# Feed-forward rows: a row normalised one step sooner, Silu ahead of Abs of x, and a new order of VectorE's step

## The edit

ScalarE normalises tile n+3 instead of n+2 in its step, after the copy of the transposed h; Silu stands ahead of Abs of x; the two copies of x's transposed parts are split, with Abs of h between them. In VectorE's step the maximum over x's blocks and that over h's blocks come directly after the product, the scales and their reciprocal are spread between the two roundings of x, and the output's sum comes after them. The hardware loop covers steps 6 to 23 instead of 6 to 29, and the steps after it are written out.

```diff
--- before.py
+++ after.py
@@ -350,7 +350,7 @@
 
         def row_tiles(n):
 
-            return range(-2, 6), (6, ROWS - 2), range(ROWS - 2, ROWS + 4)
+            return range(-2, 6), (6, ROWS - 8), range(ROWS - 8, ROWS + 4)
 
         def ffn_head(step, *iterations):
 
@@ -859,18 +859,21 @@
                 if isinstance(m, int) and m == 2 * NT - 1:
                     act.wait_ge(rstd2_ready, B)
                     act.wait_ge(mv2_copied, B)
+                wait(act, fxn_ready, m)
                 act.activation(f_xc, x1[:, one(m), :].rearrange("p o e -> p (o e)"), ACT.Identity,
                                bias=neg_mean2[:, one(m)]).then_inc(fxc_ready, 1)
                 act.wait_ge(fxc_ready, m + 1)
                 wait(act, fxy_ready, m - 1)
                 act.activation(f_xn[:, par, :], f_xc, ACT.Copy, scale=rstd2[:, one(m)]).then_inc(fxn_ready, 1)
 
-            def x_parts(m, par):
+            def x_high(m, par):
 
                 act.wait_ge(fxT_ready, m + 1)
                 wait(act, fgu_ready, m - 1)
                 act.activation(f_xqT_high[:, par, :, :], ps_x[:, 0:E].rearrange("p (c t) -> p c t", c=EC),
                                ACT.Copy).then_inc(fxT_taken, 1)
+            def x_low(m, par):
+
                 act.wait_ge(fxlow_made, m + 1)
                 act.activation(f_xqT_low[:, par, :, :], ps_x[:, 0:E].rearrange("p (c t) -> p c t", c=EC),
                                ACT.Copy).then_inc(fxlow_ready, 1)
@@ -882,26 +885,28 @@
                 act.activation(f_xa, f_xy[:, par, :], ACT.Abs, scale=PULL).then_inc(fxa_ready, 1)
 
             def ffn_step(n, par):
-                x_norm(n + 2, par)
                 m = n - 3
                 if live(m):
                     act.wait_ge(fhT_ready, m + 1)
                     wait(act, fdn_ready, m - 1)
                     act.activation(f_hqT[:, 1 - par, :, :].rearrange("p c t -> p (c t)"), ps_h[:, 0:IC * P], ACT.Copy).then_inc(fhT_taken, 1)
-                if live(n + 2):
-                    x_abs(n + 2, par)
+                x_norm(n + 3, 1 - par)
                 m = n
                 if live(m):
                     act.wait_ge(fgate_ready, m + 1)
                     wait(act, fh_ready, m - 1)
                     act.activation(f_sil[:, par, :], ps_gu[:, 0:I], ACT.Silu).then_inc(fsil_ready, 1)
+                if live(n + 2):
+                    x_abs(n + 2, par)
                 if live(n + 1):
-                    x_parts(n + 1, 1 - par)
+                    x_high(n + 1, 1 - par)
                 m = n - 1
                 if live(m):
                     act.wait_ge(fhy_ready, m + 1)
                     wait(act, fhd_ready, m)
                     act.activation(f_ha, f_hy[:, 1 - par, :], ACT.Abs, scale=PULL).then_inc(fha_ready, 1)
+                if live(n + 1):
+                    x_low(n + 1, 1 - par)
             batches(act, body)
 
             step(B, 0)
@@ -911,9 +916,11 @@
             step(B, 2)
             x_norm(1, 1)
             step(B, 3)
-            x_parts(0, 0)
+            x_high(0, 0)
+            x_low(0, 0)
             x_abs(1, 1)
             take_O(N_OCT - 1, 1)
+            x_norm(2, 0)
 
             ffn_head(ffn_step, 0)
             take_oT(N_OCT - 1, 1, M0)
@@ -1121,46 +1128,50 @@
                 lo = 0 if live(mh) else NHB
                 hi = NHB + NXB if live(mx) else NHB
 
+
                 if live(mh):
                     dve.wait_ge(fgu_ready, mh + 1)
                     dve.wait_ge(fsil_ready, mh + 1)
                     wait(dve, fhy_ready, mh)
                     dve.tensor_tensor(f_h, f_sil[:, 1 - par, :], ps_gu[:, I:2 * I], ALU.mult).then_inc(fh_ready, 1)
-                if live(mt):
-                    dve.wait_ge(fxa_ready, mt + 1)
-                    dve.scalar_tensor_tensor(f_xt, f_xa, MAGIC, f_xy[:, 1 - par, :], ALU.max, ALU.add).then_inc(fxu_ready, 1)
                 if live(mx):
                     dve.wait_ge(fxn_ready, mx + 1)
                     dve.tensor_reduce(ps_am[:, NHB:NHB + NXB], blocks(f_xn[:, par, :]), op=ALU.max, axis=AX.X,
                                       apply_absolute_value=True).then_inc(fxm_ready, 1)
+                if live(mh):
+                    dve.wait_ge(fh_ready, mh + 1)
+                    dve.tensor_reduce(ps_am[:, 0:NHB], blocks(f_h), op=ALU.max, axis=AX.X, apply_absolute_value=True).then_inc(fhm_ready, 1)
+
+                if live(mt):
+                    dve.wait_ge(fxa_ready, mt + 1)
+                    dve.scalar_tensor_tensor(f_xt, f_xa, MAGIC, f_xy[:, 1 - par, :], ALU.max, ALU.add).then_inc(fxu_ready, 1)
+                if lo < hi:
+                    if live(mx):
+                        dve.wait_ge(fxm_ready, mx + 1)
+                        wait(dve, fxq_ready, mx - 2)
+                    if live(mh):
+                        dve.wait_ge(fhm_ready, mh + 1)
+                        wait(dve, fhq_ready, mh - 1)
+                    dve.tensor_scalar(f_s[:, par, lo:hi], ps_am[:, lo:hi], -1.0 / 6.0, -MIN_SCALE, ALU.mult, ALU.min)
+                    dve.tensor_scalar(f_r[:, lo:hi], ps_am[:, lo:hi], TIE_DOWN / 6.0, MIN_SCALE, ALU.mult, ALU.max).then_inc(fsr_ready, 1)
                 if live(mt):
                     dve.wait_ge(fxu_ready, mt + 1)
                     dve.scalar_tensor_tensor(f_xt, f_xa, MAGIC, f_xt, ALU.max, ALU.subtract).then_inc(fxd_ready, 1)
-                if live(mh):
-                    dve.wait_ge(fh_ready, mh + 1)
-                    dve.tensor_reduce(ps_am[:, 0:NHB], blocks(f_h), op=ALU.max, axis=AX.X, apply_absolute_value=True).then_inc(fhm_ready, 1)
+                if lo < hi:
+                    dve.wait_ge(fsr_ready, n + 3)
+                    dve.reciprocal(f_r[:, lo:hi], f_r[:, lo:hi]).then_inc(fr_ready, 1)
                 if live(mt):
                     dve.wait_ge(fxd_ready, mt + 1)
                     wait(dve, fxT_ready, mt - 1)
                     dve.tensor_tensor(blocks(f_xq[:, 1 - par, :]), blocks(f_xt), spread(f_s[:, 1 - par, NHB:NHB + NXB], NXB),
                                       ALU.mult).then_inc(fxq_ready, 1)
+
                 if live(mo):
                     dve.wait_ge(fdn_ready, mo + 1)
                     if not (isinstance(mo, int) and mo < 2):
                         dve.wait_ge(stored[par], 8 * (mo - par))
                     dve.tensor_tensor(f_out[:, par, :], ps_y[:, par, :], x1[:, one(mo), :].rearrange("p o e -> p (o e)"),
                                       ALU.add).then_inc(fout_ready, 1)
-                if lo < hi:
-                    if live(mx):
-                        dve.wait_ge(fxm_ready, mx + 1)
-                        wait(dve, fxq_ready, mx - 1)
-                    if live(mh):
-                        dve.wait_ge(fhm_ready, mh + 1)
-                        wait(dve, fhq_ready, mh - 1)
-                    dve.tensor_scalar(f_s[:, par, lo:hi], ps_am[:, lo:hi], -1.0 / 6.0, -MIN_SCALE, ALU.mult, ALU.min)
-                    dve.tensor_scalar(f_r[:, lo:hi], ps_am[:, lo:hi], TIE_DOWN / 6.0, MIN_SCALE, ALU.mult, ALU.max).then_inc(fsr_ready, 1)
-                    dve.wait_ge(fsr_ready, n + 3)
-                    dve.reciprocal(f_r[:, lo:hi], f_r[:, lo:hi]).then_inc(fr_ready, 1)
                 if live(m2):
                     dve.wait_ge(fha_ready, m2 + 1)
                     wait(dve, fhq_ready, m2)
```

## What the kernel has to compute

```python
def fp4_quant_dequant(x):
    xb = x.reshape(shape[:-1] + (shape[-1] // BLOCK, BLOCK))
    scale = jnp.max(jnp.abs(xb), axis=-1, keepdims=True) / 6.0
    scale = jnp.maximum(scale, jnp.float32(1e-12))
    xn = xb / scale
    idx = jnp.searchsorted(_MID, jnp.abs(xn))
    q = _GRID[idx] * jnp.sign(xn) * scale
    return q.reshape(shape)

gate = fp4_linear(x, w_gate)      # 256 -> 704
y = fp4_linear(x, w_up)           # 256 -> 704
h = jax.nn.silu(gate) * y
return fp4_linear(h, w_down)      # 704 -> 256
...
x = x + _L0_xattn_ref(_layernorm(x, axis=-1), ...)
x = x + _L0_ffn_ref(_layernorm(x, axis=-1), w_gate, w_up, w_down)
```

## Baseline

| what | value |
|---|---|
| median of 3 runs | 956.67 us (955.68 to 958.33) |
| the profiled execution, its own time | 957.63 us |
| span of the profiled execution | 955.8 us |
| TensorE busy | 900.2 us, 94% |
| VectorE busy | 715.0 us, 75% |
| ScalarE busy | 612.0 us, 64% |
| GpSimd busy | 534.8 us, 56% |
| mean granted TensorE clock | 0.991 |
| 760 to 810 us of the span: TensorE, VectorE, ScalarE, GpSimd busy | 47.35, 43.97, 25.41, 12.42 us |
| mean of one down-weight matmul (L1546) | 0.38 us |

### One profiled run, no edit

The page is one execution under the profiler, slowest core; times in us unless marked ns, Lnnn a source line. Parts: engine busy times, 40 slices in busy tenths (PEclk is TensorE's granted clock), DMA queues, the critical chain, the costliest instruction groups (busy, mean ns, idle before and its releaser), DMA issues.

```text
span 955.8 us, 20207 instructions
## 1 busy us (share of the span) xinstructions
PE 900.2 (94%) x6740; PEld 707.5 (74%) x6740; DVE 715.0 (75%) x1848; ACT 612.0 (64%) x1116; POOL 534.8 (56%) x500
## 2 busy tenths in 40 slices
PE   5799999999999999999999999898889999999997
PEld 4667778777777777777777777676667777777786
DVE  5867667677676766676766698996578888888884
ACT  3477767777777677776777778878445544444442
POOL 6777867867776686686777558854022222222222
PEclk9899999999999999999999999999989999999999
DMA  6586434334342443433435244300000000000000
GB/s 197 167 237 166 122 88 105 109 71 122 100 115 68 110 123 78 115 98 83 117 95 124 67 109 141 87 2 1 2 0 17 17 17 16 16 16 16 16 16 28
DMA packets 50792, 76.45 MB, mean 80 GB/s; under 512 B 5264, under 2 KB 22032, under 8 KB 50704
## 3 DMA queue, kind: packets, MB, share of 16 engines
q1 hardware_dynamic: 50448, 75.06, 29.5%
q10 hardware_dynamic: 256, 0.26, 0.1%
HBM read 45.16 MB, written 29.36 MB: 78 GB/s over the span
## 4 chain that ended last, share of the span: by engine, by line
PE 62%; issue 15%; ACT 10%; DVE 8%; POOL 1%; SPq 1%; DMA 1%; DVEq 0%; ACTq 0%; POOLq 0%
PE psum L1198 25%; PE psum L1335 12%; PE psum L1289 12%; PE psum L1220 5%; PE psum L1253 3%; PE psum L1230 2%; DVE att L1167 2%; ACT att L897 2%; ACT att L767 2%; ACT att L866 1%; ACT att L862 1%; DVE att L1138 1%; ACT att L774 1%; DVE att L1151 1%; PE psum L1556 1%
## 5 line engine op out<-in xcount | busy, mean ns | idle before, releaser
L1060 DVE CUSTOM_DVE_ANT_0 att<-psum,att 128x512 f32<-128x512 f32 x512 | 343.7, 687 | 167.4 <-PE psum L1289 166.3
L611 POOL TENSOR_TENSOR att<-att,neg_max 128x512 f32<-128x512 f32 x308 | 323.2, 1060 | 178.8 <-DVE neg_max L1060 176.2
L1198 PE MATMUL psum<-ident,att 128*128 128x128 f32 x2576 | 380.1, 275 | 24.9 <-ACT att L767 12.2
L1198 PEld LDWEIGHTS psum<-ident,att 128*128 128x128 f32 x2576 | 308.5, 141 | 95.6 <-ACT att L767 29.8
L767 ACT ACTIVATE att<-psum 128x512 f32<-128x512 f32 x512 | 299.3, 599 | 124.6 <-PE psum L1198 120.2
L1289 PE MATMUL psum<-stack 128*128 128x512 f32 x512 | 269.7, 528 | 8.5 <-DMA stack<-q_hl 6.0
L692 POOL TENSOR_TENSOR att<-att 128x704 f32<-128x704 f32 x32 | 61.6, 1927 | 182.9 <-DVE att L1176 182.9
L774 ACT ACTIVATE att<-att,neg_max 128x512 f32<-128x512 f32 x204 | 147.0, 721 | 10.3 <-DVE neg_max L1060 10.3
L1289 PEld LDWEIGHTS psum<-stack 128*128 128x128 f32 x512 | 97.7, 191 | 43.0 <-issue 31.1
L1335 PE MATMUL psum<-att 128*32 128x256 f32 x2048 | 123.8, 382 | 0.0
L1546 PE MATMUL psum<-att 128*128 128x256 f32 x384 | 92.9, 380 | 2.7 <-ACT att L890 2.7
(11 more groups left out here) (98 smaller groups left out, 1023.0 us busy)
## 6 DMA issues: line engine op xcount, KB each, us to landing
stack<-qk_planes SPq DMA_DIRECT2D x124, 192.0 KB, 4.0
qk_planes<-k_hl SPq DMA_DIRECT2D x48, 256.0 KB
qk_planes<-q_hl SPq DMA_DIRECT2D x48, 256.0 KB
att<-in_fside_1xSxS_dram SPq DMA_DIRECT2D x32, 256.0 KB, 2.8
att<-in_ctx_dram SPq DMA_DIRECT2D x8, 512.0 KB, 6.6
out_dram<-att SPq DMA_DIRECT2D x32, 128.0 KB, 1.7
x<-in_x_dram SPq DMA_DIRECT2D x1, 2560.0 KB, 13.1
x<-in_x_dram SPq DMA_DIRECT2D x3, 512.0 KB, 7.7
```

The costliest lines, as they stand in the source:

```text
L611: pool.tensor_tensor(prob[:, slot, :], prob[:, slot, :], neg_max[:, slot:slot + 1].to_broadcast([P, S]), ALU.subtract).then_inc(less_pool, 1)
L1060: dve.tensor_tensor_reduce(out=prob[:, slot, :], in0=ps_score[:, SCORE_BANK[2 * S_ + r], :], in1=bias_m[:, tt, :], scale=-1.0, scalar=BIG, ...
L1198: return pe.transpose(out_, in_, ident[:, :])
```

## Measured

Change in run time: -2.4%.

The changed kernel takes 933.62 us, the median of four runs (932.97 to 934.34), where the kernel before takes 956.67 us beside it, the median of three (955.68 to 958.33). A fourth run of the kernel before was a slow one, of 1137.72 us, and is left out. The ratio of the two kernels is 0.9757, with a 95% interval of 0.9738 to 0.9776. The two profiled executions, from which the table is taken, lie 24.0 us apart.

A forecast was written before the change was run, and what follows sets the result against it. The prediction took TensorE to bound the loop, with one local wait per step: 0.52 us times some 28 steps is 14.6 us, with about 1.5 us of drain 16 us, so 956.7 - 16 = 941 us, range 935 to 950 us.

The forecast's parts named there:

- TensorE sets the pace, and stands still once a step: Feed-forward loop: TensorE bounds the 8.07 us step and loses 0.52 us at the subtraction matmul, waiting for ScalarE's first copy.
- a step of 7.55 us: Feed-forward loop: the step length expected after the change, which VectorE must then keep up with.
- VectorE's 0.9 us of waiting for the normalised row: VectorE's idle time per loop step, taken away by the sooner row and moved operation, leaving it about 7.2 us.
- Silu first lets the copy end in time: ScalarE in the loop: with Silu first, the copy ends near 784.9 us, ahead of 785.05 us, and TensorE's wait goes.
- 0.52 us a step over 28 steps, 14.6 us: Feed-forward loop: the gain from removing TensorE's wait in some 28 steps, 14.6 us in all.
- The head should hardly change: Head before the steady loop: TensorE waits there for VectorE's backlog, so hardly any change was expected.
- A drain shorter by 1 to 2 us: End of the kernel: VectorE no longer running behind TensorE may save 1 to 2 us; about 1.5 us was counted.
- The way to slower: Loop: second copy behind Abs of h delays the next gate product, 0.3 us more a step, about 965 us; slower chance 0.05.

## Afterwards

### Why the time fell by more than was predicted

The kernel went from 956.7 to 933.6 us, and the two profiled executions lie 24.0 us apart. The main cause is that the row is normalised one step sooner. In the kernel before, a closed ring of waits through ScalarE and VectorE, with one matmul of TensorE in it, set the step of 8.07 us: VectorE waited for the normalised row, and ScalarE could normalise the next row only behind Abs of x, Silu, two copies and Abs of h, the first of which waited for VectorE's work on that same row. With the row made a step ahead VectorE never waits for it, the ring is open, and TensorE runs without a gap at 7.41 us a step. Shown by four runs: with the sooner row alone the kernel takes 934.5 us, against 957.4 us before (the median of 19 executions beside these runs) and 933.6 us with everything; with all but the sooner row, the new loop bounds kept, it takes 953.2 us; with Silu ahead of Abs of x alone 946.8 us; with VectorE's new order alone 961.0 us, slower than before.

**TensorE sets the pace, and stands still once a step: the first half failed.** The prediction said that TensorE set the pace of the loop and lost 0.52 us a step in one local stall, which Silu's place behind Abs of x made. TensorE was 94% busy and its wait was as read, but the wait was the ring's slack seen from TensorE. The chain of waits through one whole step shows the ring in the trace of the kernel before, with 0.40 us of TensorE in 8.08 us. The prediction still came to a step of 7.55 us, near TensorE's own 7.41 us. That is in part luck: it counted VectorE's 0.9 us of waiting for the normalised row as removed too, as something that VectorE needs to keep up, and that was the cause itself.

**Silu first lets the copy end in time: true, but not the cause.** The copy ends in time wherever Abs of x finds its operand ready, also with Silu behind it: so it was with the sooner row alone. Had Silu's place been the cause, putting Silu first alone would have given the whole gain; it gave 10.6 of some 23 us, and VectorE still waited for the normalised row.

**0.52 us a step over 28 steps, 14.6 us: too small.** Between the profiled executions the step lost 0.66 us, and 27 steps gave 17.5 us. From the first six down products to the second six it took 783.75 to 785.80 = 2.05 us before and 779.92 to 781.33 = 1.41 us after, 0.64 us less. The prediction counted only the time until the subtraction could begin. After the stall the next matmul started 0.23 us behind the subtraction (785.57 and 785.80 us); in an unbroken stream the subtraction takes 0.12 us in the chain of waits. By this reckoning the stall cost 0.11 us behind itself as well. The Trainium skill, in "TensorE: Matmul & The Clock Gate", section "Back-to-back issue gap", puts an isolated matmul's gap at full clock at the number of columns over 2.4 plus 2.5 ns, by which 256 columns would be 109 ns, an estimate. The trace's 0.12 us is near that, though here the matmul stands in a stream.

**The head should hardly change: this is the step that failed most, by 5.85 us between the profiled executions.** The prediction put the head at nothing, because TensorE waits there for VectorE's backlog. But the ring held there too. TensorE waited for the first copy until 703.17 us, for 2.50 us: Silu stood behind Abs of x, which waited for VectorE, which had itself waited 1.89 us for a normalised row. After, that wait of TensorE is 0.47 us, and GpSimd starts on the first rounded tile of h at 699.23 instead of 702.83 us. With all but the sooner row the gate product of tile 4 begins at 712.50 us, and with it at 709.13 us; so 3.4 us of the head, waits and clock together, go with the sooner row, by one profile of each.

The clock goes with the waits. Before, the granted clock was 0.50, the lower of its two levels (1.2 GHz), from about 702.7 us, near the end of the wait of 2.50 us, to about 709.5 us, and gate products began 0.43 us apart instead of 0.23. Between 703 and 708 us the mean granted clock was 0.50 to 0.66 in the profiled executions of all four kernels in which the ring is closed (the kernel before, Silu first alone, VectorE's order alone, the whole without the sooner row), and 1.00 in those of the two in which it is open. That is one profile of each. The Trainium skill, in "TensorE: Matmul & The Clock Gate", section "Why this matters for your kernels", warns of idle gaps between bursts of matmuls as what lowers the clock. The trace agrees as far as that the clock fell within a gap, with TensorE busy for 3.68 of the 6 us from 697 to 703 us.

An earlier fall before, to a mean of 0.76 between 684 and 691 us, is left unexplained. It made sixteen products of the attention's last stage take 5.41 instead of 3.72 us, 1.7 of the head's 5.85 us. It came behind a wait of 1.92 us at 684.10 us; but with the sooner row alone TensorE waited 1.95 us at the same place, and the clock stayed at full speed. So the wait by itself does not bring it, and that part is not shown to be the change's. The same kernel also differs from one execution to the next: of the 19 executions of the kernel before beside the experiments, eleven took 956.67 to 957.83 us at a mean granted clock of 0.991, six took 954.53 to 955.77 us at 0.993 to 0.995, and two 960.11 and 960.22 us at 0.988 and 0.987. With the sooner row alone one of four took 3.1 us longer than the others, at 0.992 against 0.995 to 0.996. So some 2 us of the difference between the two profiled executions can be the clock's chance and not the change.

**A drain shorter by 1 to 2 us: it was 0.6 us, and for another reason.** The drain is the time from tile 31's gate product to the end. The prediction expected it shorter because VectorE would no longer run behind TensorE. But with the sooner row alone, where VectorE does not run behind, it is 23.30 us as before, and with Silu first alone 23.30 us too. It is 22.69 us with the whole change, 22.73 us with VectorE's new order alone and 22.67 us with all but the sooner row. So the 0.6 us are VectorE's new order's. GpSimd's scaling of the last h tile but one began 942.04 - 932.50 = 9.54 us behind tile 31's gate product before and 918.04 - 909.11 = 8.93 us behind it after, which is the 0.61 us: in the old order VectorE first waits 0.77 us for the down product of an earlier tile, to make the output's sum, and in the new order the scales go ahead of that sum. The rest is the same in both: for each of the last tiles TensorE's down products, 2.86 us, and ScalarE's copy ahead of them, 0.81 us, follow each other.

**The way to slower did not occur.** With VectorE late, the second copy behind Abs of h could have delayed the next gate product. VectorE ends its step early enough, and the next gate product does not wait for it anywhere between 710 and 910 us. It does matter once the ring is closed: with all but the sooner row, Abs of h and the second copy are links of it.

How the 24.0 us of the spans divide (5.85 head, 17.54 loop, 0.61 drain) against a forecast of 0, 14.6 and 1.5 explains why 941 us was 7 us too high and the range, from 935 us, too narrow below. The 5.85 us of the head are net: the changed kernel reached the gate product of tile 0 at 679.51 us, 1.62 us later than the kernel before, so that between the gate products of tiles 0 and 4 it gained 7.47 us. How these divide between waits, clock and chance was not measured apart.

### What to carry to other kernels

When a busy engine has a small regular wait, follow the chain of waits through one whole period before naming the engine the bottleneck: if the chain returns to its start over other engines, the ring's length is the step, and the edit that counts is the one that opens it, here by making an operand one iteration ahead. A reordering inside a closed ring can make the kernel slower, even where it shortens an engine's own step. And a ring that delays the loop can delay its head as well, where the waits are longer; here a lower clock went with them.

### What the runs showed of the hardware

VectorE's new order does shorten its own step. While VectorE was catching up and waited for nobody, its last operation came 6.84 us apart in the kernel after, and 7.15 us apart in the kernel with the sooner row alone and the old order. The first two lines are the kernel after, the next two the other:

```profile
712.23 0.88 DVE L1191 TENSOR_TENSOR att<-att 128x704 f32<-128x704 f32 x1
...
719.07 0.88 DVE L1191 TENSOR_TENSOR att<-att 128x704 f32<-128x704 f32 x1
```

```profile
720.22 0.89 DVE L1182 TENSOR_TENSOR att<-att 128x704 f32<-128x704 f32 x1
...
727.37 0.89 DVE L1182 TENSOR_TENSOR att<-att 128x704 f32<-128x704 f32 x1
```

The operations are the same. Nearly all of the 0.31 us lies at one of them, the first rounding of x. In the old order the operation behind it starts 0.62 us after it, in the new one 0.33 us after it. In the old order it runs while GpSimd scales the rounded h (L692). These are the two lines in the kernel with the sooner row alone and the old order:

```profile
720.38 1.97 POOL L692 TENSOR_TENSOR att<-att 128x704 f32<-128x704 f32 x1 [5.23 <-DVE att L1178]
721.94 0.69 DVE L1133 SCALAR_TENSOR_TENSOR att<-att 128x256 f32<-128x256 f32 x1
```

In the kernel after, GpSimd's scaling ends at 714.36 us, and the first rounding (L1147) begins at 715.17 us and lasts 0.41 us. In the kernel before, 27 of its 32 first roundings (L1131) begin while GpSimd's scaling is running. They last 0.59 or 0.69 us, and each ends 0.27 to 0.29 us behind the end of GpSimd's. The other five, with GpSimd idle, last 0.42 us. So this operation of VectorE is held until GpSimd's has ended, and the new order moves it to where GpSimd is done. That is read from the times; no run was made for it. Behind TensorE's 7.41 us the gain stays hidden. In the closed ring it is no link, as VectorE waits for the normalised row behind it.
